# Two pairs of samples in flight in the token stage, four samples in the router and expert stages

**Trace summary.** One profiled execution on the slowest core, in us unless ns is written; L12 is line 12 of the kernel. 1 busy time (PEld: TensorE's weight loads), 2 busy tenths in 40 slices (PEclk: granted clock), 3 DMA queues, 4 the chain that ended last, 5 costly groups with the idle time before them and its releaser, 6 DMA issues. The chain is left out here.

```text
span 14214.1 us, 173798 instructions
## 1 busy us (share of the span) xinstructions
PE 9459.0 (67%) x41773; PEld 6115.5 (43%) x41773; DVE 8492.2 (60%) x30628; ACT 5385.3 (38%) x12834; POOL 2229.9 (16%) x2261
## 2 busy tenths in 40 slices
PE   2198599995795999999999999998960010000010
PEld 1187477773583544444444444444950000000010
DVE  5555566664676888888888888886648511111112
ACT  1165266662353555555555555554530000000000
POOL 0000000000000000000000000000000477777774
PEclk6598699997897999999999999998975555555555
DMA  0000000000001333333333333332010152222222
GB/s 4 5 1 3 4 1 1 1 1 3 2 1 49 93 98 97 93 96 93 96 93 97 93 97 97 94 96 49 1 24 0 27 47 23 21 21 21 21 27 38
DMA packets 452718, 614.21 MB, mean 43 GB/s; under 512 B 167338, under 2 KB 420804, under 8 KB 431583
## 3 DMA queue, kind: packets, MB, share of 16 engines
q1 hardware_dynamic: 377058, 564.22, 16.4%
q0 software_dynamic: 74592, 38.28, 4.5%
HBM read 368.03 MB, written 43.76 MB: 29 GB/s over the span
## 5 line engine op out<-in xcount | busy, mean ns | idle before, releaser
L1766 PE MATMUL pm_out<-pm_w,pm_tab 128*128 128x484 f32 x8192 | 4013.2, 571 | 3.1 <-DVE pm_w L2010 2.8
L1871 ACT ACTIVATE pm_e<-pm_sums 128x484 f32<-128x484 f32 x4096 | 2316.0, 573 | 1520.1 <-PE pm_sums L1781 1505.7
L2010 DVE SCALAR_TENSOR_TENSOR pm_w<-pm_sums,pm_e 128x484 f32<-128x484 f32 x4096 | 2656.0, 649 | 157.2 <-ACT pm_e L1871 140.0
L2674 POOL DMA_INDIRECT g_got<-gat_sources,ed_idx x2048 | 1983.4, 968 | 691.0 <-issue 674.6
L1766 PEld LDWEIGHTS pm_out<-pm_w,pm_tab 128*128 128x128 f32 x8192 | 1557.1, 192 | 976.3 <-issue 625.1
L2682 PE MATMUL g_ps<-k_ident,g_xs 121*128 121x121 f32 x32 | 10.6, 435 | 2503.2 <-DVE g_xs L2798 2503.2
L1781 PE MATMUL pm_sums<-pm_mv,pm_pick 96*128 96x484 bf16 x4096 | 1515.9, 370 | 40.4 <-DVE pm_w L2010 20.4
L2811 DVE TENSOR_TENSOR g_e<-g_got,g_b 128x512 f32<-128x512 f32 x16 | 11.1, 692 | 1815.9 <-DMA g_got<-gat_sources,ed_idx 1815.8
L2682 PEld LDWEIGHTS g_ps<-k_ident,g_xs 121*128 121x128 f32 x32 | 5.1, 182 | 2506.2 <-DVE g_xs L2798 2506.2
L113 POOL TENSOR_TENSOR xn<-h,s_st 121x1024 f32<-121x1024 f32 x1 | 2.9, 2938 | 5476.5 <-DVE s_st L94 5476.5
L2743 ACT ACTIVATE g_ex<-g_ex 128x1024 f32<-128x1024 f32 x16 | 16.9, 1056 | 2187.5 <-DVE g_ex L2826 2187.5
(11 more groups left out here) (560 smaller groups left out, 18811.0 us busy)
## 6 DMA issues: line engine op xcount, KB each, us to landing
pm_tab<-in_L_ffn_tables SPq DMA_DIRECT2D x128, 2048.0 KB, 8.3
pm_mv<-pm_parts SPq DMA_DIRECT2D x3072, 60.5 KB, 2.4
g_got<-gat_sources,ed_idx POOLq DMA_INDIRECT x2048, 2.6
pm_gb<-pk_threshold_rows SPq DMA_DIRECT2D x128, 242.0 KB, 7.7
gat_running<-g_rec SPq DMA_DIRECT2D x16, 1536.0 KB, 5.7
gat_expert_rows<-g_y SPq DMA_DIRECT2D x32, 242.0 KB
g_y<-gat_expert_rows SPq DMA_DIRECT2D x4, 1936.0 KB
gat_heads<-ed_same SPq DMA_DIRECT2D x4, 1024.0 KB
```

Of the source, the lines that this page charges most:

```text
L1766: pe.matmul(out[:, hd % 2, 0:CHUNK], tab[hd % 2][:, t, :], w[:, t % NW, :], start=(t == 0), stop=(t == KT - 1)).then_inc(used, 1)
L1871: a.activation(e[:, t % NW, :], sums[:, t % NB, 0:CHUNK], ACT.Exp).then_inc(exp_ready, 1)
L2010: v.scalar_tensor_tensor(out=w[:, t % NW, :], in0=sums[:, t % NB, 0:CHUNK], scalar=0.0, in1=e[:, t % NW, :], op0=ALU.is_gt, op1=ALU.mult). ...
L2674: g.indirect_dma_start(got[c][:, w, :], None, rows, bass.IndirectOffsetOnAxis(ap=idx[:, i * W + w:i * W + w + 1].bitcast(U32), axis=0)).th ...
```

**Old kernel.**

- median of 3 runs: 14225.08 us (14223.12 to 14230.86)
- profiled execution, its own time: 14215.88 us
- its span in the trace: 14214.1 us
- PE (matmul) busy: 9459.0 us, 67% of the span
- DVE busy: 8492.2 us, 60%
- ACT busy: 5385.3 us, 38%
- mean granted TensorE clock: 0.817 of full speed

**Reference program.**

```python
# x: (32, 250, 64); 242 tokens per sample after windowing
def _L0_tok_ref(x, W_qry, W_key, v, b):
    WIN = 9
    ...
    key = jnp.einsum('nwsc,cu->nwsu', x_win, W_key)
    qry = jnp.einsum('nwc,cu->nwu', x_ctr, W_qry)
    score = jnp.einsum('nwsu,u->nws', jnp.tanh(qry[:, :, None, :] + key + b), v)
    weight = jax.nn.softmax(score, axis=2)
    out = jnp.einsum('nwsc,nws->nwc', x_win, weight)
...
def _L0_ffn_ref(x, attention_mask, wr, br, w1, b1, w2, b2):
    weights = (jnp.einsum('bsd,do->bso', x, wr) + br)[..., 0]
    ...
    _, idx = jax.lax.top_k(weights, k)
    sel_idx = idx[:, :kk]
    sel = jnp.take_along_axis(x, sel_idx[:, :, None], axis=1)
    h = jax.nn.gelu(jnp.einsum('bkd,dh->bkh', sel, w1) + b1)
    y = jnp.einsum('bkh,hd->bkd', h, w2) + b2
    w_sel = jnp.take_along_axis(weights, sel_idx, axis=1)
    y = y * w_sel[..., None]
    ...
    return processed + x
...
def _L1_ffn_ref(x, W1, b1, Wg, bg, Wd, bd):
    ...
    H = jax.nn.gelu(xf @ W1 + b1, approximate=False)
    probs = jax.nn.softmax((H @ Wg + bg) / TEMP, axis=-1)
    assign = jnp.argmax(probs, axis=-1)
    for e in range(Wd.shape[0]):
        y = H @ Wd[e] + bd[e]
        sel = (assign == e)[:, None]
        out = out + jnp.where(sel, probs[:, e:e + 1] * y, 0.0)
```

**Change tried.** The token stage has two of every buffer and a semaphore for each of two pairs. They share the PSUM banks of the projection and of the scores, so the second waits until ScalarE has read the first's out of them; each has a transposing bank of its own (bank 5, which the projection uses too, for the second). Every engine does a phase, or a run of phases, for one pair and then for the other, and a round covers four samples. The router and expert stages have four lanes with two PSUM banks each instead of two lanes with four, so phases that had banks of their own share one: the router's matmul result lies beside the transposed input, the hidden layer takes the bank of the spread weights, and the experts' outputs take the banks of the transposed input and of the hidden layer. The two stages share four semaphores, which count on from one stage to the next. In the key-value stage of layer 2 three semaphores that SyncE raises behind waits, and on which nothing waits, become one.

```diff
-    def __init__(self, sems, phases):
-        self.sem = sems
-        self.end, total = {}, 1
+    def __init__(self, sems, phases, start=0):
+        self.sem, self.first = sems, start + 1
+        self.end, total = {}, start + 1
         for p in phases:
             name, _, weight = p.partition(":")
             assert name not in self.end, name
             total += int(weight or 1)
             self.end[name] = total
-        self.per = total - 1
+        self.per = total - self.first
...
+class Lanes:
+
+    def __init__(self, sems):
+        self.sems, self.count = sems, 0
+
+    def chain(self, phases, rounds):
+        ch = Chain(self.sems, phases, self.count)
+        self.count += 1 + rounds * ch.per
+        return ch
...
-        x = sb("x", [128, L])
-        key, qry = sb("key", [128, L]), sb("qry", [128, T])
-        th, e = sb("th", [128, WIN, T]), sb("e", [128, WIN, T])
-        mx, den, num = sb("mx", [128, T]), sb("den", [128, T]), sb("num", [128, T])
+        two = range(2)
+        per = lambda n, s: [sb(f"{n}{c}", s) for c in two]
+        x, key, qry = per("x", [128, L]), per("key", [128, L]), per("qry", [128, T])
+        th, e = per("th", [128, WIN, T]), per("e", [128, WIN, T])
+        mx, den, num = per("mx", [128, T]), per("den", [128, T]), per("num", [128, T])
         ps = ctx.enter_context(nc.psum_tensor("tok_ps", [128, 8, BANK], F32))
...
+        ROUNDS = B // 4
+        ch = Chain([ctx.enter_context(nc.semaphore(f"tok_step{c}")) for c in two], [
             "x:16", "project", "evac", "add", "tanh", "score", "score_out", "max", "sub", "exp",
             "den", "weigh", "num", "recip", "out", "turn", "store"])
-        step = ch.sem[0]
+        step, done = ch.sem, ch.after
         TPS = [(s, ps[:, s // 2, (s % 2) * T:(s % 2 + 1) * T]) for s in range(WIN)]
+        TURN = [7, 5]
         with nc.Block() as block:
             @block.sync
             def _(sp):
-                sp.sem_inc(step, 1)
-                with sp.Fori(0, B // 2) as i:
-                    sp.wait_ge(step, ch.before(i))
-                    sp.dma_start(x[:, :], A["xT"][bass.ds(i, 1), :, :].rearrange("a p n -> (a p) n")).then_inc(step, 16)
+                start_lanes(sp, ch)
+                with sp.Fori(0, ROUNDS) as i:
+                    for c in two:
+                        sp.wait_ge(step[c], ch.before(i))
+                        sp.dma_start(x[c][:, :], A["xT"][bass.ds(i * 2 + c, 1), :, :].rearrange("a p n -> (a p) n")).then_inc(step[c], 16)
 
             @block.tensor
             def _(pe):
-                with pe.Fori(0, B // 2) as i:
-                    pe.wait_ge(step, ch.after(i, "x"))
-                    pe.matmul(ps[:, 5, 0:L], wkey[:, :], x[:, :], start=True, stop=True)
-                    pe.matmul(ps[:, 6, 0:T], wqry[:, :], x[:, W0:W0 + T], start=True, stop=True).then_inc(step, 1)
-                    pe.wait_ge(step, ch.after(i, "tanh"))
-                    for s, dst in TPS:
-                        mm = pe.matmul(dst, vblk[:, :], th[:, s, :], start=True, stop=True)
-                    mm.then_inc(step, 1)
-                    pe.wait_ge(step, ch.after(i, "out"))
-                    for t in range(NT):
-                        mm = pe.transpose(ps[0:TP, 7, t * 128:(t + 1) * 128], num[:, t * TP:(t + 1) * TP], k["ident"][:, :])
-                    mm.then_inc(step, 1)
+                with pe.Fori(0, ROUNDS) as i:
+                    for c in two:
+                        pe.wait_ge(step[c], done(i, "x"))
+                        if c:
+                            pe.wait_ge(step[0], done(i, "evac"))
+                        else:
+                            pe.wait_ge(step[1], ch.before(i))
+                        pe.matmul(ps[:, 5, 0:L], wkey[:, :], x[c][:, :], start=True, stop=True)
+                        pe.matmul(ps[:, 6, 0:T], wqry[:, :], x[c][:, W0:W0 + T], start=True, stop=True).then_inc(step[c], 1)
+                    for c in two:
+                        pe.wait_ge(step[c], done(i, "tanh"))
+                        if c:
+                            pe.wait_ge(step[0], done(i, "score_out"))
+                        for s, dst in TPS:
+                            mm = pe.matmul(dst, vblk[:, :], th[c][:, s, :], start=True, stop=True)
+                        mm.then_inc(step[c], 1)
+                    for c in two:
+                        pe.wait_ge(step[c], done(i, "out"))
+                        for t in range(NT):
+                            mm = pe.transpose(ps[0:TP, TURN[c], t * 128:(t + 1) * 128], num[c][:, t * TP:(t + 1) * TP], k["ident"][:, :])
+                        mm.then_inc(step[c], 1)
 
             @block.scalar
             def _(a):
-                with a.Fori(0, B // 2) as i:
-                    a.wait_ge(step, ch.after(i, "project"))
-                    a.activation(key[:, :], ps[:, 5, 0:L], ACT.Copy)
-                    a.activation(qry[:, :], ps[:, 6, 0:T], ACT.Identity, bias=bias[:, :]).then_inc(step, 1)
-                    a.wait_ge(step, ch.after(i, "add"))
-                    a.activation(th[:, :, :], th[:, :, :], ACT.Tanh).then_inc(step, 1)
-                    a.wait_ge(step, ch.after(i, "score"))
-                    a.activation(e[:, 0:8, :].rearrange("p (k s) w -> p k (s w)", s=2), ps[:, 0:4, 0:2 * T], ACT.Copy)
-                    a.activation(e[:, 8, :], ps[:, 4, 0:T], ACT.Copy).then_inc(step, 1)
-                    a.wait_ge(step, ch.after(i, "sub"))
-                    a.activation(e[:, :, :], e[:, :, :], ACT.Exp).then_inc(step, 1)
+                with a.Fori(0, ROUNDS) as i:
+                    for c in two:
+                        a.wait_ge(step[c], done(i, "project"))
+                        a.activation(key[c][:, :], ps[:, 5, 0:L], ACT.Copy)
+                        a.activation(qry[c][:, :], ps[:, 6, 0:T], ACT.Identity, bias=bias[:, :]).then_inc(step[c], 1)
+                    for c in two:
+                        a.wait_ge(step[c], done(i, "add"))
+                        a.activation(th[c][:, :, :], th[c][:, :, :], ACT.Tanh).then_inc(step[c], 1)
+                    for c in two:
+                        a.wait_ge(step[c], done(i, "score"))
+                        a.activation(e[c][:, 0:8, :].rearrange("p (k s) w -> p k (s w)", s=2), ps[:, 0:4, 0:2 * T], ACT.Copy)
+                        a.activation(e[c][:, 8, :], ps[:, 4, 0:T], ACT.Copy).then_inc(step[c], 1)
+                    for c in two:
+                        a.wait_ge(step[c], done(i, "sub"))
+                        a.activation(e[c][:, :, :], e[c][:, :, :], ACT.Exp).then_inc(step[c], 1)
 
             @block.vector
             def _(v):
-                with v.Fori(0, B // 2) as i:
-                    v.wait_ge(step, ch.after(i, "evac"))
-                    for s in range(WIN):
-                        ins = v.tensor_tensor(th[:, s, :], key[:, s:s + T], qry[:, :], ALU.add)
-                    ins.then_inc(step, 1)
-                    v.wait_ge(step, ch.after(i, "score_out"))
-                    v.tensor_reduce(mx[:, :], e[:, :, :].rearrange("p s w -> p w s"), AX.X, ALU.max).then_inc(step, 1)
-                    v.wait_ge(step, ch.after(i, "max"))
-                    v.tensor_tensor(e[:, :, :], e[:, :, :], repeat(mx[:, :], WIN), ALU.subtract).then_inc(step, 1)
-                    v.wait_ge(step, ch.after(i, "exp"))
-                    v.tensor_reduce(den[:, :], e[:, :, :].rearrange("p s w -> p w s"), AX.X, ALU.add).then_inc(step, 1)
-                    v.wait_ge(step, ch.after(i, "den"))
-                    for s in range(WIN):
-                        ins = v.tensor_tensor(e[:, s, :], e[:, s, :], x[:, s:s + T], ALU.mult)
-                    ins.then_inc(step, 1)
-                    v.wait_ge(step, ch.after(i, "weigh"))
-                    v.tensor_reduce(num[:, :], e[:, :, :].rearrange("p s w -> p w s"), AX.X, ALU.add).then_inc(step, 1)
-                    v.wait_ge(step, ch.after(i, "num"))
-                    v.reciprocal(den[:, :], den[:, :]).then_inc(step, 1)
-                    v.wait_ge(step, ch.after(i, "recip"))
-                    v.tensor_tensor(num[:, :], num[:, :], den[:, :], ALU.mult).then_inc(step, 1)
-                    v.wait_ge(step, ch.after(i, "turn"))
-
-                    v.tensor_copy(h[:, bass.ds(i * 4, 4), :].rearrange("p (b t) c -> p t b c", b=2),
-                                  ps[0:TP, 7, 0:256].rearrange("p (t b c) -> p t b c", t=NT, b=2)).then_inc(step, 1)
+                by_token = lambda ap: ap[:, :, :].rearrange("p s w -> p w s")
+                with v.Fori(0, ROUNDS) as i:
+                    for c in two:
+                        v.wait_ge(step[c], done(i, "evac"))
+                        for s in range(WIN):
+                            ins = v.tensor_tensor(th[c][:, s, :], key[c][:, s:s + T], qry[c][:, :], ALU.add)
+                        ins.then_inc(step[c], 1)
+                    for c in two:
+                        v.wait_ge(step[c], done(i, "score_out"))
```

(128 more changed lines are left out.)

1 line of the change is left out of this document (removed).

**Effect.** The edit saved 2.5% of the run time.

| | before | after |
|---|---|---|
| median | 14224.62 us (8 runs, 14222.78 to 14230.86) | 13875.99 us (8 runs, 13869.0 to 13880.73) |
| ratio of after to before | | 0.9754, 95% interval 0.9743 to 0.9765 |
| profiled execution, its span | 14214.1 us | 13860.4 us (its own time 13862.15) |
| PE (matmul) busy | 9459.0 us | 9354.4 us |
| DVE busy | 8492.2 us | 8478.1 us |

A forecast was written before the change was run, and what follows sets the result against it. The prediction took three stages as chains handed between engines, VectorE nearest to a bound but waiting. Gains of 186 + 55 + 53 = 294 us from 14,225 gave 13,931 us, range 13,880 to 13,980.

The forecast's parts named there:

- VectorE's idle time in the three stages: Token, router and expert stages: only part of VectorE's 298, 167 and 247 us of idle time can go.
- The forecast's strongest rival: Unchanged stages, 90% of the time, run 2.5% slower through buffer placement or a lower clock: 14,260 us; slower given 0.02.
- VectorE comes nearest to a bound in all three stages: Token, router and expert stages: VectorE is nearest to a bound, yet busy only 376, 160 and 192 us.
- Token stage: Two pairs per round, 8 fills instead of 16: idle 8 x (5.1 + 7.3 + 1.6) = 112, a gain of 186 us.
- The 1.6 us: Token stage, per round: wait left open because the second pair's scores wait for the shared banks.
- The wait for load and projection: Token stage: x still loads only after the copy into h, so a 5.1 us fill stays once per round.
- The waits behind the scores: Token stage: the remaining waits, for exp and turn, 52 us, are covered.
- Router stage: Four samples per round leave about 14 us idle per round, 112 in all: a gain of 55 us.
- 8.7 us of wait per round for y: Router stage: the 89.0 us y wait, mostly TensorE working through all lanes' hidden matmuls, shrinks to 8 x 8.7 only.
- Expert stage: Longer bursts overlap three biases and run more after the clock's rise: idle 194, a gain of 53 us.
- 13.4 us of wait per round: Expert stage: wait left for down matmuls, 141.7 us before, with the clock rising about half way through a burst of before.
- 10.4 us per round to the wait for the logits: Expert stage: wait of 10.4 us left before the logits in each round.

**Why the gain was there and the forecast too small.**

**The main cause is the overlap of lanes on a chain of dependent steps.** In the three stages no engine was busy for more than 59% of the time. VectorE was idle for 298 of 674, 167 of 327 and 247 of 439 us, waiting for TensorE and ScalarE to hand it the next tile of the same pair of samples or the same two samples. With twice the samples in flight it works on one lane (a sample, or in the token stage a pair) while the others pass through the other engines, and idles 104, 101 and 171 us. With all the new buffers, banks and rounds in place but the groups of lanes run one after the other, the kernel took 14,168.4 us, and 292 of the 349 us were gone. With only the token stage changed the kernel took 14,027.4 us, 198 less than before, and its two other stages stayed within 3 us of before: the gains of the stages add.

**The second cause is TensorE's clock, and it is where the forecast was too small.** The same matmuls took 12, 38 and 50 us less in the three stages. Windows of one round of the expert stage before. They show TensorE's hidden matmuls, its gate matmuls, the gap in which VectorE works on the logits, and the first and second half of the down burst. Each window has its start and end, its length, then the busy times of TensorE, its weight loads, VectorE, ScalarE and GpSimd; the number behind these is the granted clock, where 0.50 is 1.2 GHz and 1.00 is 2.4 GHz:

```profile
3303.00:3306.10 3.10, 3.04 (x8) 2.58 (x9) 0.00 (x0) 2.40 (x5) 0.00 (x0) 0.50 0.00 0
3306.10:3308.40 2.30, 2.23 (x18) 2.06 (x16) 0.21 (x2) 1.69 (x2) 0.00 (x0) 0.87 0.00 0
3308.40:3310.80 2.40, 0.00 (x0) 0.00 (x0) 2.27 (x29) 1.22 (x4) 0.00 (x0) 0.85 0.00 0
3310.80:3316.00 5.20, 5.20 (x6) 2.10 (x7) 0.05 (x1) 0.60 (x1) 0.00 (x0) 0.50 0.00 0
3316.00:3321.00 5.00, 4.95 (x11) 1.80 (x9) 1.30 (x3) 0.00 (x0) 0.00 (x0) 0.91 0.00 0
```

and of the changed kernel, with four lanes (hidden in two parts, gate, and behind the gap the down burst in two parts):

```profile
3053.80:3056.00 2.20, 2.20 (x6) 1.86 (x7) 0.00 (x0) 2.10 (x7) 0.00 (x0) 0.50 0.00 0
3056.00:3059.00 3.00, 3.00 (x14) 2.67 (x12) 0.00 (x0) 2.48 (x4) 0.00 (x0) 0.78 0.00 0
3059.00:3062.40 3.40, 3.35 (x33) 3.26 (x31) 0.53 (x4) 1.86 (x2) 0.00 (x0) 1.00 0.00 0
...
3066.20:3071.20 5.00, 4.98 (x6) 2.10 (x7) 0.22 (x3) 0.42 (x1) 0.00 (x0) 0.52 0.00 0
3071.20:3082.50 11.30, 11.30 (x27) 4.60 (x25) 3.87 (x6) 0.00 (x0) 0.00 (x0) 1.00 0.00 0
```

In both rounds the burst behind an idle stretch begins at the lower level and rises on its way, the down burst as well as hidden and gate together. A burst of four lanes pays that slow start once where two bursts of two lanes paid it twice: 16.35 us of down matmuls for four samples, against 2 x 10.15. In the token stage the second pair's score burst starts only 2.1 us behind the first's, and in five of eight rounds it took 3.95 us, where the bursts of the kernel before took 6.1 on average. The Trainium skill, in "TensorE: Matmul & The Clock Gate", section "What's actually happening", puts it that "the default state is throttled, and activity releases the throttle"; the rows agree, with 0.50 at the head of the bursts and up to 1.00 in their later part.

Matmuls added to fill TensorE's idle time, whose output nobody reads, price it. They only add work, and shortened the three stages of the kernel before by 32, 35 and 55 us, those of the changed kernel by 12, 7 and 25:

| stage, us | before | after | gain | forecast | before, clock held up | after, clock held up | gain, clock held up |
|---|---|---|---|---|---|---|---|
| token | 674 | 477 | 197 | 186 | 642 | 465 | 177 |
| router | 327 | 256 | 71 | 55 | 292 | 249 | 43 |
| expert | 439 | 357 | 82 | 53 | 384 | 332 | 52 |
| sum | | | 350 | 294 | | | 272 |

Between kernels whose mean clock in a stage is about alike (0.64 and 0.63, 0.81 and 0.82, 0.95 and 0.97) the change gains 272 us. The other 78 of the 350 come with the clock: lanes in flight fill TensorE's gaps, as the added matmuls do. The split is an estimate: the added matmuls cost something themselves, and in the token stage they did more for the kernel before (97.6 us of score matmuls became 64.9) than for the changed one (85.5 became 76.5), so the overlap's share there is rather more than 177 us.

The steps of the forecast, one by one:

- That VectorE's idle time in the three stages is what goes, and that the stages add up on their own: right. The other stages moved by 4 us. The forecast's strongest rival had them 2.5% slower; 2.5% of their 12,785 us is 320 us, so its time would have been 14,251 us, not 14,260.
- That VectorE comes nearest to a bound in all three stages: a misreading. It is the busiest engine in the token stage (376 us), but in the router and expert stages TensorE was busy 189 and 259 us, and VectorE 160 and 192. The sum rests on VectorE's waits and not on this, but it is TensorE's own time that came out shorter.
- Token stage, 186 us forecast and 197 measured: half as many waits for load and projection (8 x 5.1 us), and a wait for scores of 7.3 us per round for the first pair and 1.6 for the second. The mechanism was right. Mis-sized was the second pair's score burst. The 1.6 us is what a burst of 6.2 us leaves, as one took in the kernel before: 6.2 and 2.05 of ScalarE's copies, less 6.65 of VectorE's work on the first pair. It took 3.95 us in five rounds, with nothing left open, and 5.63 in three, with 1.09 open (score wait 62.8 us in all, not 71). The wait for load and projection came to 34.0 us instead of 41, as the second pair's copy runs during the load. The waits behind the scores, taken as covered, kept 4.6 us, in front of the copies.
- Router stage, 55 forecast and 71 measured: left were 8.7 us of wait per round for y, the output of the feed-forward's second matmuls, and 14 us for all waits. In the round whose four lanes' hidden matmuls took 5.10 us, VectorE waited 7.5 us for y; 8.7 fits 6.3 us of them, 1.6 for each lane, near the kernel before's pace of 3.59 for two. Over the stage they took 44.5 us (57.2 before), the matmuls that spread the router's weights fell from 57.3 to 44.5 and the down ones from 41.0 to 28.0. The comparison waits 6.7 us (29.9 before), where about 14 had been left, and y 63.2, not 70.
- Expert stage, 53 forecast and 82 measured, the largest miss. The forecast names the clock's rise for the down burst alone (13.4 us of wait per round, measured 98.8 / 8 = 12.4), and gives 10.4 us per round to the wait for the logits, ahead of which the hidden matmuls run. These fell from 57.5 to 42.8 us in all, and the logits wait came to 71.2 us, not 83 (96.4 in the kernel before).
- No term at all was given to VectorE's busy time; only idle time was to go. It fell by 3, 5 and 6 us: the records of tiny steps run back to back overlap, as with the expert stage's reciprocal, where two take 0.27 us and four 0.35 (4.4 to 2.8 us for 32).

TensorE's matmuls in the two stages with the larger misses, before and then after; the first two lines of each are the router stage's spreading and hidden matmuls, the third the expert stage's hidden ones:

```profile
L566 PE MATMUL f_ps<-f_dg,f_ones 121*128 121x242 f32 x128 | 57.3, 628 | 13.7 <-DVE f_dg L608 13.7
L571 PE MATMUL f_ps<-f_xT,f_w 128*128 128x242 f32 x128 | 57.2, 628 | 80.5 <-DVE f_rank L628 80.5
L1043 PE MATMUL f_ps<-f_xT,f_w 128*128 128x242 f32 x128 | 57.5, 630 | 5.9 <-ACT f_xT L1067 5.9
```

```profile
L599 PE MATMUL f_ps<-f_dg,f_ones 121*128 121x242 f32 x128 | 44.5, 526 | 6.8 <-DVE f_dg L641 6.8
L604 PE MATMUL f_ps<-f_xT,f_w 128*128 128x242 f32 x128 | 44.5, 526 | 71.5 <-DVE f_rank L661 71.5
L1077 PE MATMUL f_ps<-f_xT,f_w 128*128 128x242 f32 x128 | 42.8, 509 | 0.6 <-ACT f_xT L1101 0.4
```

So the step that failed is the pace of TensorE's bursts. The forecast writes no durations down for them, but the waits that it left fit matmuls that stay at the lower clock for longer than they did. VectorE's waits came out 42 us shorter than forecast, about what those for these bursts came out shorter (8 us for the scores, 6 for y, 7 for the comparison, 12 for the logits, 8 for the down matmuls), and its busy time 14 us shorter. Together these are the 56 us by which the forecast was too small.

**What to carry to other kernels.**

Where every engine of a stage is idle for two fifths of the time and the steps form a chain, put a second group in flight and let each engine do a phase for all groups before the next: two-fold buffers with the groups run in turn brought 57 us of the 349, 40 of them from the load that came early. Take TensorE's durations for the new schedule by the clock that it will run at, not by the rows of the old one: look at the granted clock at the head and the tail of a burst, and count slow starts per sample, as these halve. By the Trainium skill ("TensorE: Matmul & The Clock Gate", section "Loop structure matters more than you think"), whether matmuls stay warm is decided by the loop nest. The runs agree: with the same buffers and the same number of rounds, running the groups together and not in turn raised the granted clock of the three stages from 0.59, 0.62 and 0.71 to 0.62, 0.69 and 0.73.

**What the runs showed of the hardware.**

That added, useless matmuls make a kernel faster was expected; that they can fail to was not. In the kernel before with 15 of them (30 records) behind the last bias of each round of the expert stage, the granted clock was 1.00 while they ran, and 0.50 again in the burst behind the gap that they left. Windows of that kernel, the head of one round and then its end, with the added matmuls and the gap behind them:

```profile
3235.80:3237.00 1.20, 0.78 (x3) 0.40 (x3) 0.23 (x2) 0.60 (x3) 0.00 (x0) 0.50 0.00 0
3237.00:3240.30 3.30, 3.30 (x8) 2.81 (x9) 0.00 (x0) 2.32 (x4) 0.00 (x0) 0.50 0.00 0
3240.30:3243.40 3.10, 3.10 (x17) 3.05 (x15) 0.17 (x1) 1.86 (x2) 0.00 (x0) 0.50 0.00 0
...
3257.50:3259.50 2.00, 2.00 (x19) 1.85 (x17) 2.00 (x3) 0.00 (x0) 0.00 (x0) 1.00 0.00 0
3259.50:3262.90 3.40, 0.04 (x1) 0.00 (x0) 3.03 (x5) 0.00 (x0) 0.00 (x0) 0.94 0.00 0
```

The gap of 3.4 us itself still shows 0.94, and the hidden burst that follows it (3264.0 to 3267.3) 0.50, like the one at the head. The gate matmuls then ran at 0.50 where the kernel without added matmuls had 0.87; the stage took 437 us, as good as unchanged. With 26 of them, up to about 1 us before the round, and 8 instead of 6 ahead of the down burst, the same stage ran at 0.95 and took 384 us. One of four executions of the kernel with 15 was 45 us faster than the others, at a mean clock of 0.830 instead of 0.825; it has no trace, so whether the expert stage's clock stayed up in it is open.
